# A wait for the landing of all additions at the end of GpSimd's program

### What does this kernel compute?

```python
x = x + xattn0(layernorm(x), ctx)
x = x + ffn0(layernorm(x))
x = x + xattn1(layernorm(x), ctx)
# x + the last block, over T = 2048 rows, 8 experts, 2 picked for each row
scores = softmax(h @ gate_w.T)                 # h = layernorm(x)
topk_ids, topk_w = grouped_topk(scores)
gate, up = split(einsum('th,eih->tei', h, w13))
act = silu(gate) * up * combine[:, :, None]
out = x + einsum('tei,ehi->th', act, w2)
```

### What does the change do?

The last thing in GpSimd's program is now a wait until all 39 additions have landed. SyncE's equal wait stays.

```diff
                 add(t)
                 if t + AHEAD < NT:
                     fetch(t + AHEAD)
+            pool.wait_ge(added, 16 * NT)
 
 
         @block.scalar
```

### What does the profiler show before the change?

How to read it: one execution, slowest core, us unless ns; L and a number is a source line. 1 busy time by engine, 2 the same in 40 slices (tenths; PEclk the granted TensorE clock), 3 DMA queues, 4 the chain that set the end, 5 groups by cost and what they waited for, 6 DMA issues and landing times.

```text
span 554.3 us, 11058 instructions
## 1 busy us (share of the span) xinstructions
PE 537.5 (97%) x3967; PEld 443.4 (80%) x3968; DVE 283.2 (51%) x847; ACT 253.9 (46%) x587; POOL 168.5 (30%) x152
## 2 busy tenths in 40 slices
PE   9999999999999999999999999999999999999993
PEld 8787868777555677777776789999999999999992
DVE  5867676988452776855778775632121212121210
ACT  1243576353356766678788725622222121212120
POOL 2211000102163221342222052354444444444332
PEclk9999999999999999999999999999999999999997
DMA  8930000000110000110380678968888888888712
GB/s 322 400 137 1 2 0 2 1 1 1 38 39 0 2 2 1 55 62 1 116 303 7 211 241 250 265 213 269 238 241 248 231 253 224 255 224 252 208 20 27
DMA packets 28651, 74.30 MB, mean 134 GB/s; under 512 B 5600, under 2 KB 20320, under 8 KB 23360
## 3 DMA queue, kind: packets, MB, share of 16 engines
q1 hardware_dynamic: 14368, 57.68, 29.3%
q0 software_dynamic: 7488, 10.39, 11.3%
q10 hardware_dynamic: 6752, 5.67, 3.2%
HBM read 62.88 MB, written 10.85 MB: 133 GB/s over the span
## 4 chain that ended last, share of the span: by engine, by line
PE 91%; DMA 2%; DVE 2%; ACT 2%; issue 1%; SPq 1%; POOLq 0%; DVEq 0%; ACTq 0%
PE ps L892 62%; PE ps L1188 12%; PE ps L896 10%; DMA ring<-in_fold 2%; PE ps L1036 1%; PE ps L1045 1%; ACT ring L607 1%; PE ps L1048 1%; PE ps L1039 1%; PE ps L976 1%; PE ps L1019 1%; ACT ring L614 1%; DVE heads_out L1723 0%; POOLq L70 0%; DVE by_query L1719 0%
## 5 line engine op out<-in xcount | busy, mean ns | idle before, releaser
L892 PE MATMUL ps<-keep,arena 128*128 128x128 f32 (+2 forms) x976 | 114.9, 274 | 0.0
L892 PEld LDWEIGHTS ps<-keep,arena 128*128 128x128 f32 x976 | 112.8, 192 | 1.5 <-issue 1.1
L2009 DVE TENSOR_TENSOR keep<-keep,ps 128x512 f32<-128x512 f32 x39 | 26.8, 686 | 148.0 <-PE ps L892 140.0
L412 POOL DMA_INDIRECT out_x<-arena,row_no x38 | 59.9, 1576 | 101.4 <-ACT arena L668 79.6
L1188 PE MATMUL ps<-arena,keep 128*128 x312 | 73.7, 380 | 0.1
L371 POOL TENSOR_TENSOR ring<-arena,keep 128x512 f32<-128x512 f32 x32 | 33.4, 1047 | 98.4 <-PE ps L892 81.2
L657 ACT COPY keep<-ps 128x256 f32<-128x256 f32 x39 | 14.5, 372 | 105.5 <-PE ps L896 105.5
L1188 PEld LDWEIGHTS ps<-arena,keep 128*128 128x128 f32 x312 | 56.4, 190 | 6.6 <-issue 0.5
L607 ACT ACTIVATE ring<-ps,mx 128x128 f32<-128x128 f32 x192 | 52.1, 403 | 7.4 <-DVE mx L1709 6.2
L892 PE MATMUL ps<-ring,arena 128*32 128x128 f32 (+1 forms) x640 | 53.3, 349 | 1.4 <-ACT ring L614 1.3
L363 POOL TENSOR_TENSOR var_x<-var_x,minus_half 128x4 f32<-128x4 f32 x16 | 16.5, 1035 | 114.4 <-DVE var_x L1565 114.4
(11 more groups left out here) (266 smaller groups left out, 813.7 us busy)
## 6 DMA issues: line engine op xcount, KB each, us to landing
arena<-in_w SPq DMA_DIRECT2D x29, 1024.0 KB, 5.3
w_first<-in_w SPq DMA_DIRECT2D x10, 1024.0 KB, 5.8
arena<-in_w SPq DMA_DIRECT2D x8, 512.0 KB, 6.3
keep<-in_keep SPq DMA_DIRECT2D x1, 3115.0 KB, 20.9
ring<-in_fold SPq DMA_DIRECT2D x1, 2112.0 KB, 12.7
arena<-in_x SPq DMA_DIRECT2D x4, 512.0 KB, 10.5
arena<-in_ctxT SPq DMA_DIRECT2D x4, 512.0 KB, 7.3
out_x<-arena ACTq DMA_DIRECT2D x4, 512.0 KB, 3.4
```

The source lines that it names most:

```text
L412: pool.indirect_dma_start(out=out_d, out_offset=bass.IndirectOffsetOnAxis(ap=rows_at, axis=0), in_=YO[t % DEEP], in_offset=None, compute_o ...
L892: ins = pe.matmul(out, w, m, start=(k == 0), stop=(k == len(pairs) - 1))
L2009: dve.tensor_tensor(HA[r % 2], HA[r % 2], ps[:, 2 * (r % 2) + 1, :], ALU.mult).then_inc(act_ok, 1)
```

### How fast was the old version?

| what | us |
|---|---|
| time, median of 3 | 556.46 (556.31 to 556.92) |
| the profiled execution's own time | 556.14 |
| its span | 554.3 |
| PE busy | 537.5 (97%) |
| POOL busy | 168.5 (30%) |
| out_x<-arena,row_no POOLq DMA_INDIRECT, issue to landing | 3.9 |

### Faster or slower?

The kernel needs nearly the same time, 0.42% more.

| | before | after |
|---|---|---|
| median of 8 executions, us | 556.95 | 559.24 |
| lowest to highest, us | 556.31 to 557.70 | 558.65 to 559.80 |
| ratio after to before, 95% interval | | 1.0042 (1.0031 to 1.0053) |
| span of the profiled execution, us | 554.3 | 557.2 |

A forecast was written before the change was run, and what follows sets the result against it. The prediction took GpSimd's closing DRAIN to bound the end. Started at the landing, about 549.9 us, and taking about 5.6 us, it would move the end by about 1.4 us, to 557.9 us; range 552.6 to 558.9 us.

The forecast's parts named there:

- GpSimd's DRAIN as what sets the end: At the kernel's end: GpSimd's DRAIN, 8.2 us from 545.9, ends at 554.1, and everybody else's end hangs on it.
- the 4.2 us that the DRAIN had lasted beyond the landing: Behind the last addition's landing at about 549.8 us: the DRAIN lasts 4.2 us longer without traffic, held likeliest to be work.
- a slow notice of something in flight: Third case, at GpSimd's closing DRAIN: the 4.2 us are late notice of an addition in flight; without one, nearly free.
- rival of a nearly free DRAIN: At the end: DRAIN short with nothing in flight, up to 3.9 us fall away, 552.6 us; chance of faster 0.33.
- nothing ahead of the last addition would move: Before 546.12 us: the change acts only behind the last addition, so nothing earlier moves; TensorE is done by then.
- the DRAIN, begun at the landing, for 5.6 us: At the end: some overlap is lost, the DRAIN takes about 5.6 us from 549.9, moving the end about 1.4 us.
- two of its own cases: At the closing DRAIN: work blind to the landing, 558.7 us; or landing first, then 4.2 us work, 556.5 to 557.
- The first of its three cases: At the closing DRAIN: its 6.4 us are work that doesn't look at the landing; lost overlap 2.2 us, 558.7 us.
- the start of the sum: The whole kernel's time before the change, to which the predicted move of the end, about 1.4 us, was added.

### Why was the prediction right in its cause and too small in its size?

The forecast was 557.9 us, 1.4 us more than before, with a range of 552.6 to 558.9 us. The kernel took 559.24 us, 2.3 us more.

The main cause of the slowdown: GpSimd's DRAIN, the instruction that closes its program and on which all other engines wait, takes 6.43 us after 78 indirect DMAs (the gathers and additions of the kernel). Before the change these 6.4 us began while the last addition was still in flight, and the flight didn't make them longer. The new wait lets the DRAIN begin only behind the landing, so the flight comes on top. From the moment GpSimd's engine was done, the DRAIN ended after 6.44 us before the change and after 8.79 us with it, 2.35 us apart; the medians are 2.29 us apart.

- The prediction named GpSimd's DRAIN as what sets the end, with everybody else waiting for it. Right: it ends at 554.1 of a span of 554.3 before, at 557.0 of 557.2 after.
- It took the 4.2 us that the DRAIN had lasted beyond the landing for work, not for a slow notice of something in flight. Right: a DRAIN begun with everything landed took 6.43 us, not nearly zero. Its rival of a nearly free DRAIN would have given 552.6 us. But the ground for it was thin (4.2 us without DMA traffic), and the chances say so: 0.38 for slower, 0.33 for faster. That the direction came out is no strong credit.
- It said that nothing ahead of the last addition would move, and put the cost of the added instruction itself at nothing without saying so. Right: with a wait on a count already reached in its place the ratio was 1.0009 (0.9999 to 1.0018). With two small computations in place of the wait, which kept GpSimd's engine busy 2.1 us longer, the kernel took 558.72 us, nearly as slow as the change.
- The step that failed is the size of one term: it took the DRAIN, begun at the landing, for 5.6 us. That counts 0.8 of the 2.2 us between the engine's end and the landing as waiting, and no row gave a reason for this share; it lies between two of its own cases. The DRAIN took 6.43 us, as long as with the addition in flight. The first of its three cases, work that doesn't look at the landing, moves the end by 2.2 us to 558.7 us, and 2.35 us is what the profiles show.
- The range ended at 558.9 us, 0.2 above that case, though the case was worked out from a median of three executions, 556.46. Over eight executions before takes 556.95, and 556.95 + 2.2 is 559.15, against 559.24 measured. The range left no room for a half microsecond that the start of the sum was off.
- What makes the DRAIN long isn't in the prediction. With a second DRAIN right behind the first, the second took 47 ns. One ahead of the first indirect DMA ended within 0.1 us of the computation that it waited for. With six indirect DMAs since the last DRAIN, all landed, it took 0.53 us; with 78, 6.43 us. Between those two that is (6.43 - 0.53) / 72 = 0.08 us for each: the DRAIN is a bill for the indirect DMAs since the last one.
- With the bill made small by two earlier DRAINs in GpSimd's program, the same wait cost 0.2 us from the engine's end to the end of the DRAIN (2.75 against 2.52 us, one profile of each). So a wait for the landing isn't dear by itself; it costs the part of the DRAIN that had run during the flight.

The Trainium skill, page "DMA: Bandwidth & Descriptors", section "Anatomy of one DMA — SWDGE (gpsimd) path", gives a fixed cost of about 2.0 us for a DMA issued by GpSimd plus the bytes at 436 GB/s; for the 128 KB of one addition (128 rows of 256 numbers in float32) that makes an estimate of 2.3 us. Counted from the engine's end, the trace agrees: 2.2 us lie between 547.68 and SyncE's release at 549.9 in the profile before. Counted from the issue it doesn't: the landing took 3.7 us, 1.56 of them on the engine.

What stays open is how flight and bill are interleaved. With 48, 30 and 24 indirect DMAs behind it and one or more in flight, the DRAIN ended 4.6, 3.25 and 3.45 us behind the engine (the 24 are those between two DRAINs put behind the additions of tiles 20 and 32, with 521.2 + 5.96 as the end and 523.71 as the engine's), each 0.6 to 1.5 us over what 0.08 us for each would make. So the bill doesn't simply run beside the flight as the count of 78 suggests. The DRAINs with something in flight lie as near to another rule: behind the landing of the last DMA (3.4 to 3.8 us after its issue) they lasted 0.3, 1.1, 1.3, 2.1 and 4.3 us more for 6, 24, 30, 48 and 78 indirect DMAs, which is 0.04 to 0.06 us for each. Then the agreement of 6.44 and 6.43 us is in part a coincidence of this count, and the wait would cost something else at another one. Only the count of 6 was tried with the wait and without it, beside the 78; the 2.35 us for this kernel are measured either way.

Whether gathers and additions are billed alike wasn't tested by itself, but the numbers point to it: (0.534 - 0.047) / 6 = 0.081 us for additions alone, (6.430 - 0.047) / 78 = 0.082 us for 39 of each. Nor was it told apart whether the bill goes by the DMA or by its rows, since each has 128 of them, and no row shows what the DRAIN does in that time.

### What carries over to other kernels?

Where an engine's own cleanup closes the kernel, a wait put in front of it isn't free even if another engine waits for the same thing: let the engine with the long cleanup start it at once, and let an engine with a short one (SyncE, 7 ns here) wait for the landing. Look at the DRAIN rows behind the block, and add up start and duration against the engine's last instruction and the landing. If GpSimd issued many indirect DMAs, a DRAIN in one of its idle stretches moves part of the bill off the end: with one in the middle of the expert tiles the last DRAIN took 3.25 us behind the engine and not 6.44, and the kernel 554.0 us in a single execution, against 556.7. With a second one six additions from the end the additions came late, and it took 554.8 us against 556.9.

### What did the runs show of the hardware that was not expected?

- With everything landed, GpSimd's DRAIN took about 0.08 us for each indirect DMA issued since its last DRAIN: 47 ns for none, 0.53 us for 6, 6.43 us for 78.
- At 78 it took the same with an addition in flight (6.44 us) and with everything landed (6.43 us). At 6, with one in flight, it lasted until 0.3 us behind the landing (2.5 us).
- SyncE's DRAIN took 7 ns, VectorE's 0.43 us, ScalarE's 0.5 us and TensorE's 1.5 us in the same program.
